# Clearing the operands of the distance attention at the head of GpSimd's and ScalarE's programs

## The edit

The clearing of `KP` and `VO[0]` (`prep`, n = 1) moves on GpSimd from behind the two roots to directly behind `prep` with n = 0. The clearing of `QP` moves to ScalarE, as the first event of its program (`clear`): an activation that copies the one-column tile `zero_col`, read with a broadcast, over all of `QP` (128 partitions by 4096 float32 words). It waits for `columns_set`, which GpSimd raises when `zero_col` is set. The transfers into `QP` wait for `q_cleared` as well.

```diff
-    order.some([("load", p) for p in parts] + [("prep", 0)])
+    order.some([("load", p) for p in parts] + [("prep", 0), ("prep", 1), ("clear",)])
     order.some(stagger(0.5, *[norm("xin", p, None)[:-1] for p in parts]))
-    order.some([("constants",), ("magnitudes",), ("prep_u",), ("prep", 1)])
+    order.some([("constants",), ("magnitudes",), ("prep_u",)])
...
+        columns_set, q_cleared = sem("columns_set"), sem("q_cleared")
...
             if p == 0:
                 engine.wait_ge(prep_pool, 1 if a == POS else 2)
+                if what == "q" and a == POS:
+                    engine.wait_ge(q_cleared, 1)
...
                 if n == 0:
                     pool.memset(minus_half[:, :], -0.5)
-                    pool.memset(zero_col[:, :], 0.0)
+                    pool.memset(zero_col[:, :], 0.0).then_inc(columns_set, 1)
                     pool.memset(VA[:, :, :], 1.0).then_inc(prep_step, 1)
                     return
                 if n == 1:
-                    for t in (KP, QP):
-                        pool.memset(t[:, :, :].rearrange("p h t -> p (h t)").bitcast(F32), 0.0)
+                    pool.memset(KP[:, :, :].rearrange("p h t -> p (h t)").bitcast(F32), 0.0)
...
         @block.scalar
         def _(act):
+            def clear(ev):
+                act.wait_ge(columns_set, 1)
+                q = QP[:, :, :].rearrange("p h t -> p (h t)").bitcast(F32)
+                act.activation(q, zero_col[:, :].broadcast_to([P, H * T // 2]), ACT.Copy).then_inc(q_cleared, 1)
+
```

More of the change, by code:

```diff
@@ L1140, in down @@
                 copy_out(ev, MID[0:AR, cols(p)], M(ev)[0:AR, 0:width(p)], ACT.Relu, bias=SEL[0:AR, 0, AR:DOWN])
-            walk({"magnitudes": magnitudes, "tern": tern, "shift": shift, "prep_fc": prep_fc, "prep_pr": prep_pr,
+            walk({"clear": clear, "magnitudes": magnitudes, "tern": tern, "shift": shift, "prep_fc": prep_fc, "prep_pr": prep_pr,
                   "prep_u": prep_u, "a_q": a_q, "a_k": a_k, "proj_q": proj_q, "proj_k": proj_k, "weigh": weigh, "unturn":
```

## What the kernel has to compute

```python
x = x + _L0_attn_a_ref(_layernorm(x), Wq, bq, Wk, bk, Wv, bv)              # causal, one head
x = x + _L0_ffn_ref(_layernorm(x), fast_b, w_fc, w_proj, u, v, gate)       # ternary weights
x = x + _L0_attn_b_ref(_layernorm(x), ..., rel_table)                      # 16 heads, distance term
x = x + _L0_ffn_ref(_layernorm(x), ...)
x = x + _L1_attn_a_ref(_layernorm(x), ...)                                 # 16 heads, full
x = x + _L1_ffn_ref(_layernorm(x), ...)                                    # routed adapters
x = x + _L1_attn_b_ref(_layernorm(x), ...)                                 # 16 heads, window
x = x + _L1_ffn_ref(_layernorm(x), ...)

# _L0_attn_b_ref, the distance attention:
scores_content = jnp.einsum('bhid,bhjd->bhij', Q, K)
rel_pos = jnp.clip(pos[:, None] - pos[None, :] + MAX_LEN - 1, 0, 2 * MAX_LEN - 2)
scores_pos = jnp.einsum('bhid,ijd->bhij', Q, rel_table[rel_pos])
attn = jax.nn.softmax((scores_content + scores_pos) / np.sqrt(d), axis=-1)
```

## Baseline

| what | value |
|---|---|
| median time | 414.37 us (3 runs, 412.98 to 427.94) |
| profiled execution: its own time | 413.35 us |
| profiled execution: span of the slowest core | 411.2 us (8 cores: 406.1 to 411.2) |
| mean granted clock of the cores | 0.912 to 0.936 |
| TensorE matmul busy | 320.1 us (78%) |
| VectorE busy | 243.3 us (59%) |
| ScalarE busy | 150.7 us (37%) |
| GpSimd busy | 48.4 us (12%) |
| head: VA cleared by GpSimd at | 1.33 us |
| head: activation table of ScalarE loaded at | 2.01 us |
| head: first and second part of the input landed at | 3.29 and 4.69 us |
| head: first work of ScalarE after its table load at | 10.81 us |
| transfers | 17.67 MB, mean 43 GB/s |

### Its profile

How to read it: one execution, slowest core, us unless ns; L and a number is a source line. 1 busy time by engine, 2 the same in 40 slices (tenths; PEclk the granted TensorE clock), 3 DMA queues, 4 the chain that set the end, 5 groups by cost and what they waited for, 6 DMA issues and landing times.

```text
span 411.2 us, 9802 instructions; the slowest of 8 cores (406.1 to 411.2 us)
## 1 busy us (share of the span) xinstructions
PE 320.1 (78%) x4102; PEld 265.0 (64%) x4102; DVE 243.3 (59%) x648; ACT 150.7 (37%) x348; POOL 48.4 (12%) x53
## 2 busy tenths in 40 slices
PE   0748886579999999897761899899786459997866
PEld 0436775569999998785651677776575346775755
DVE  4694444526545456555342888889356636987535
ACT  1403122004333433334011466656463102555560
POOL 4370100006740400000000000000000100000000
PEclk9985997869999999998896899999999586999998
DMA  7700005671400300000202000000000186000000
GB/s 171 263 1 2 0 21 142 159 181 41 103 4 14 91 3 2 2 2 12 68 1 57 21 3 2 2 2 4 2 0 2 38 153 118 2 4 2 0 2 27
DMA packets 19147, 17.67 MB, mean 43 GB/s; under 512 B 1184, under 2 KB 18080, under 8 KB 18464
## 3 DMA queue, kind: packets, MB, share of 16 engines
q1 hardware_dynamic: 19104, 17.05, 17.5%
HBM read 12.59 MB, written 4.46 MB: 41 GB/s over the span
## 4 chain that ended last, share of the span: by engine, by line
PE 57%; DVE 15%; ACT 10%; DMA 8%; issue 7%; POOL 1%; SPq 1%; POOLq 0%; DVEq 0%; ACTq 0%
PE SB L837 9%; PE MB L939 8%; PE SB L859 7%; PE SB L808 6%; ACT PT L1075 4%; PE SB L820 4%; DVE xn L1277 3%; DMA QH<-q_scratch 3%; DVE MX L1225 3%; ACT sq L1136 2%; PE TB L737 2%; PE TB L849 2%; DMA QO<-slots_q 2%; PE SB L812 2%; PE SB L745 2%
## 5 line engine op out<-in xcount | busy, mean ns | idle before, releaser
L1075 ACT ACTIVATE PT<-SB 128x512 f32<-128x512 f32 x156 | 84.9, 594 | 111.7 <-PE SB L859 111.5
L1225 DVE TENSOR_REDUCE MX<-SB 128x128 bf16<-128x512 f32 (+3 forms) x122 | 100.2, 825 | 23.5 <-PE SB L808 12.5
L1233 DVE TENSOR_REDUCE NM<-TB 128x2 bf16<-128x256 bf16 (+2 forms) x83 | 38.7, 467 | 34.5 <-PE TB L849 34.2
L859 PE MATMUL SB<-negident_b,NM 128*128 128x256 bf16 (+1 forms) x372 | 50.0, 263 | 9.0 <-DVE NM L1233 9.0
L808 PE MATMUL SB<-QO,KO 128*128 128x128 bf16 x368 | 35.2, 230 | 18.6 <-DMA KO<-slots_k 7.7
L837 PE MATMUL SB<-QH,W 128*128 128x128 f32 x320 | 48.9, 291 | 0.0
L720 POOL TENSOR_TENSOR rs<-var,minus_half 128x2 f32<-128x2 f32 x16 | 11.1, 691 | 277.9 <-DVE nhvar L1259 277.9
L808 PEld LDWEIGHTS SB<-QO,KO 128*128 128x128 bf16 x368 | 23.6, 102 | 31.3 <-issue 17.9
L859 PEld LDWEIGHTS SB<-negident_b,NM 128*128 128x128 bf16 x372 | 31.3, 99 | 16.3 <-DVE NM L1233 11.6
L737 PE MATMUL TB<-ident_b 128*128 128x128 bf16 x550 | 37.1, 229 | 5.8 <-POOL rs L720 5.8
L837 PEld LDWEIGHTS SB<-QH,W 128*128 128x128 f32 x320 | 41.5, 195 | 0.0
(11 more groups left out here) (211 smaller groups left out, 405.9 us busy)
## 6 DMA issues: line engine op xcount, KB each, us to landing
QH<-q_scratch SPq DMA_DIRECT2D x4, 1024.0 KB, 8.7
W<-packed_dram SPq DMA_DIRECT2D x1, 1874.0 KB, 16.0
PT<-packed_dram SPq DMA_DIRECT2D x1, 968.5 KB, 8.5
W<-packed_dram SPq DMA_DIRECT2D x1, 932.0 KB, 10.7
slots_k<-K SPq DMA_DIRECT2D x4, 192.0 KB, 4.5
slots_q<-Q SPq DMA_DIRECT2D x4, 192.0 KB, 3.1
KP<-slots_k SPq DMA_DIRECT2D x4, 192.0 KB
QP<-slots_q SPq DMA_DIRECT2D x4, 192.0 KB
```

The lines of the kernel that those rows point to most:

```text
L859: ins = pe.matmul(dst, NM[:, r, i:i + 1].broadcast_to([P, P]), negident_b[:, :].unsqueeze(1).broadcast_to([P, reps, P]), start=False, stop ...
L1075: act.activation(probs(a, 2 * it + hg)[:, t, h0:h0 + nh, i0:i0 + ni], slots(a, r)[:, t, :, :], ACT.Exp, scale=8.0 ** -0.5).then_inc(draine ...
L1225: ins = dve.tensor_reduce(dst, src, AX.X, ALU.max)
L1233: dve.tensor_reduce(NM[:, r, 0:q], TB[:, 0:P * q].rearrange("p (q j) -> p q j", q=q), AX.X, ALU.max).then_inc(rowmax_ready, 1)
```

## Measured

The kernel now needs 0.54% less time.

The changed kernel takes 411.25 us (median of 22 runs) against 413.65 us for the kernel before (22 runs); the ratio is 0.9946, 95% interval 0.9924 to 0.9968. That is 2.2 us less by the ratio and 2.4 us by the medians. The median before had been 414.37 us from three runs; 22 place it at 413.65 us. The forecast was 412.0 us, range 409.8 to 414.4 us, with 2.3 us taken off the earlier median.

A forecast was written before the change was run, and what follows sets the result against it. The prediction took the path to run through VectorE's normalisations, held by GpSimd's clears, then TensorE's transposes, starting at about 12.75 instead of 15.08 us. Taking 2.3 us off 414.37 us gave 412.0 us, range 409.8 to 414.4 us.

The forecast's parts named there:

- the 5.1 us of the hold: At the head, GpSimd's clears hold VectorE's first pair of normalisations: 5.74 us, against 0.61 us for the second part's pair.
- Nothing added: At the head, GpSimd's early clears end near 4.4 us and ScalarE's clear by 6.9 us, adding nothing to the path.
- The other side: On TensorE, the shift brings one more 10.3 us slice at a low granted clock: some 4 us net, ending at 418 us.
- The statistics, feared to be held: On VectorE, early clears hold the first statistics at 3.29 us; a smaller risk, costing some tenths.

## Afterwards

### Why the prediction was right

**The cause of the gain.** The forecast said that GpSimd's clears hold VectorE's normalisations and that moving them away is the gain. That is what the runs show. Before, a pair of 128x128 normalisations took 5.74 us while GpSimd cleared, after the change 0.60 us. With the clears kept all on GpSimd and only put behind the normalisations, the kernel took 410.95 us against 414.05 us (ratio 0.9922, 0.9903 to 0.9941): the full gain without an early clear and without ScalarE. With one more clear of 3.51 us in the old place the pair took 9.19 us on five of eight cores and the kernel 417.44 us against 413.28 us (ratio 1.0104, 1.0064 to 1.0143). The transfers of the weights ran alongside in all of these, and the normalisation took 0.60 us beside them, so they aren't the cause.

**The size.** The forecast took 2.3 us, not the 5.1 us of the hold, since TensorE is busy with two matmuls on weights that land near 10.8 us, until 12.7 us. In the mean of the cores the transposes moved from 14.87 to 12.53 us, 2.34 us; the last write of the first attention's result moved by 2.14 us and the whole kernel by 2.2 us (ratio 0.9946, 0.9924 to 0.9968). With these two matmuls and ScalarE's sums moved behind, the transposes started at 9.99 us: they were the second bound. Of the 2.5 us that this opened only 1.3 us were left at the end of the first attention and 0.4 us at the first statistics behind it, with 410.61 us for the kernel (ratio 0.9925, 0.9898 to 0.9952). New waits stand in it (0.52 us for a result of VectorE, 0.57 us for a copy on ScalarE), and a longer stretch at TensorE's low clock: from 20 to 40 us the granted clock was 0.66 on five cores, against 0.83 on seven in the changed kernel. Their shares stay open, so whether the rest of the hold can be had in another order is not shown. The time itself, 411.25 us, lies 0.75 us under the forecast of 412.0 us; nearly all of that is the base, as the forecast took its 2.3 us off 414.37 us, a median of three runs, and 22 runs have the kernel before at 413.65 us.

**Nothing added.** The forecast put the early clears into idle time. GpSimd cleared KP and VO from 1.27 to 4.2 us, and ScalarE took 3.62 us for QP (at most 4.9 us had been forecast), done at 5.65 us, some 5 us before its next work. There is more slack than that: with all clears on GpSimd at the head, the normalisations started 1.5 us later, at 10.33 us, and the ratio was 0.9944 (0.9926 to 0.9962). Giving QP to ScalarE thus neither gains nor costs anything that these runs can measure.

**The other side.** A further stretch of low granted TensorE clock, which would have ended at 418 us, didn't show in the changed kernel: the mean granted clock of the cores was 0.915 to 0.940 after and 0.912 to 0.936 before, and from 20 to 40 us it was 0.83 on seven cores and 0.74 on one after, 0.83 on five and 0.71 to 0.74 on three before. That this risk is a real one shows in the kernel with the two matmuls moved behind, where the same stretch has 0.66 on five cores. The statistics, feared to be held, kept their 0.49 us even under a running clear of QP.

**The rule behind it.** GpSimd's clears stop some of VectorE's operations altogether, rather than slowing them. The Trainium skill, page "SBUF — State Buffer", section "SBUF: two separate sides", states that a port pair is shared by GpSimd and by VectorE's two-port operations as an exclusive lock, that the one that starts first has it for its whole instruction, and that the other "fully blocks". The trace agrees on the blocking: of 5.74 us for the pair 5.14 us are waiting. It differs on the length: on six of eight cores the normalisation stayed held over both borders between the three clears, and not only for the clear that it met.

Which forms are held is seen in the rows: the normalisation (128x128, one input), the casts of the masks, a cast of 128x8 and a TENSOR_SCALAR of 128x2 are held, up to 3.55 us for the small ones. The copy of 128x1 (0.15 us), the statistics (0.49 us) and the Newton step with two inputs (0.35 us for two) are not. The same skill's page "VectorE: DVE Perf Modes", section "What auto-detection actually checks", has the two-port mode taken when a single source and the destination are in SBUF with even or equal outermost sizes; the held ones, of 2, 8 and 128 elements, fit that. The statistics have a single source in SBUF too, 128 elements in and 6 out, and weren't held, so these conditions alone don't decide it.

### What to carry to other kernels

A VectorE row whose duration is many times that of its twin, with no wait in front (5.74 against 0.60 us here), may be held from outside: look at what GpSimd did from its start to its end. Put GpSimd's bulk writes where VectorE waits for input or works in forms that aren't held; which engine clears, and how early, matters less than that. And count the gain only up to the next thing that stands in front of the consumer, here a transfer and two matmuls: a hold of 5.1 us was worth 2.3 us. A kernel that starts its matmuls earlier can also get a longer stretch at the low clock; compare the granted clock of the stretch before calling a missing gain slack.

### What the runs showed of the hardware

- A queued row of GpSimd clears can hold VectorE across the borders between them, but doesn't always. In the kernel before, no core's pair of normalisations was let in between KP and QP, and only two of eight (4.84 us instead of 5.74) between QP and VO; with the extra clear, three of eight cores were let in at some border. But with the clears put behind the normalisations, casts were let in at both borders on all eight cores, and with all clears at the head the 128x2 operations held by QP were let in as it ended, with VO next, on all eight. What decides this stays open.
- A small operation is held as a large one is: a cast of eight elements a partition took 3.49 us under the clear of QP (0.17 us without a clear), and a TENSOR_SCALAR of two elements 1.15 us (0.17 us).
- The holding isn't free for GpSimd either: clears that met VectorE's operations took 1.95 and 3.65 us instead of 1.81 and 3.51 us, and in the kernel before VO took 1.09 instead of 0.95 us on the two cores where VectorE had been let in.
